# The placing product of a gated recurrence: four matmuls of 64 columns, or two of 128 over masked values

## The diff under test

The keys are masked by the parity of the head alone (two products of 1024 elements in place of four), the values by the half of the heads (two products of 2048 elements, into a new tile), so that one matmul a quarter covers both head halves: 128 moving columns, two matmuls in place of four. VectorE now waits for the values, in place of TensorE; the values' load of a chunk follows the masking of two chunks before, and is paced by earlier steps.

```diff
--- before.py
+++ after.py
@@ -1154,7 +1154,7 @@
     sb, _ = alloc(nc, ctx, "rcm_")
-    return {"same4": sb("same4", [P, J, RN]), "row_heads": sb("row_heads", [P, P // J, HH * TWO]),
+    return {"same4": sb("same4", [P, J, RN]), "row_heads": sb("row_heads", [P, P // J, HH * TWO]), "own_half": sb("own_half", [P, HH]), "own_first": sb("own_first", [P, TWO]),
             "same_n": sb("same_n", [P, RN]), "own": sb("own", [P, J]), "own_two": sb("own_two", [P, TWO]),
             "own_rows": sb("own_rows", [P, J])}
@@ -1178,8 +1178,8 @@
     with layer_scope(nc) as ctx:
         sb, sem = alloc(nc, ctx)
         w_qk, wv, c_qk, cv, wa, a_log, dt_b = (w[n] for n in ("w_qk", "wv", "c_qk", "cv", "wa", "a_log", "dt_b"))
-        same4, row_heads, same_n, own, own_two, own_rows = (
-            masks[n] for n in ("same4", "row_heads", "same_n", "own", "own_two", "own_rows"))
+        same4, row_heads, same_n, own, own_two, own_rows, own_half, own_first = (
+            masks[n] for n in ("same4", "row_heads", "same_n", "own", "own_two", "own_rows", "own_half", "own_first"))
         wa_rep, a_exp = sb("pr_wa_rep", [P, HH, J, RN]), sb("pr_a_exp", [P, HH])
         head_sum, spread = sb("pr_head_sum", [P, J, REP]), sb("pr_spread", [P, UNITS, J, RN])
         sg = sb("pr_sg", [P, UNITS, T])
@@ -1488,7 +1488,9 @@
                 dve.wait_ge(masks_built, 1)
                 nc.vector.tensor_reduce(out=same_n[:, :], in_=same4[:, :, :].rearrange("p j n -> p n j"), op=ALU.add, axis=AXX)
-                nc.vector.tensor_reduce(out=own_rows[:, :], in_=row_heads[:, :, :].rearrange("p r j -> p j r"), op=ALU.add, axis=AXX)
+                link(nc.vector.tensor_reduce(out=own_rows[:, :], in_=row_heads[:, :, :].rearrange("p r j -> p j r"), op=ALU.add, axis=AXX))
+                nc.vector.tensor_reduce(out=own_half[:, :], in_=own_rows[:, :].rearrange("p (h e) -> p h e", e=TWO), op=ALU.add, axis=AXX)
+                nc.vector.tensor_reduce(out=own_first[:, :], in_=own_rows[:, :].rearrange("p (h e) -> p e h", e=TWO), op=ALU.add, axis=AXX)
                 link(nc.vector.tensor_reduce(out=own[:, :], in_=same4[:, :, :], op=ALU.add, axis=AXX))
                 nc.vector.tensor_reduce(out=own_two[:, :], in_=own[:, :].rearrange("p (i e) -> p e i", e=TWO), op=ALU.add, axis=AXX)
@@ -1638,12 +1640,13 @@
         lean = sb("rc_lean", [P, TC, PAIRS, RN])
         step_m = sb("rc_step_m", [P, 2, TC, PAIRS, TWO, RN])
         q_blk = sb("rc_q_blk", [P, 2, TC, PAIRS, J])
-        k_blk = sb("rc_k_blk", [P, 2, TC, B, HH * TWO, RN], BF16)
+        k_blk = sb("rc_k_blk", [P, 2, TC, B, TWO, RN], BF16)
+        v_blk = sb("rc_v_blk", [P, 2, TC, B, HH, RV], BF16)
         k_lean, v_lean = parts
         state = sb("rc_state", [P, B, RING, HH, RV])
         table = sb("rc_table", [P, 1])
         sq_out = sb("rc_sq_out", [P, 2, TC // TWO, HH, RV])
-        same_n, own, own_two, own_rows = (masks[n] for n in ("same_n", "own", "own_two", "own_rows"))
+        same_n, own, own_two, own_half, own_first = (masks[n] for n in ("same_n", "own", "own_two", "own_half", "own_first"))
         ps = ctx.enter_context(nc.psum_tensor("rc_ps", [P, 8, 512], F32))
         dve_step, sq_in = sem("rc_dve_step"), sem("rc_sq_in")
         row_in = [sem("rc_row_in0"), sem("rc_row_in1")]
@@ -1692,7 +1695,7 @@
             s, t0 = c % 2, c * TC
             for i in range(TWO):
                 if paced:
-                    eng.wait_ge(arg_ps[i], (c - 1) * TC + FIRST + i)
+                    eng.wait_ge(arg_ps[0], (c - 2) * TC + FIRST + i)
                 eng.dma_start(v_lean[HALF * i:HALF * i + KR, s, :, :, :].rearrange("r t b v -> r (t b v)"),
                               bc(vp_d[i, :, :, t0:t0 + TC, :, :].rearrange("a r t b v -> (a r) (t b v)").unsqueeze(0),
                                  PARTS, HROWS, TC * B * RV)).then_inc(values_in[s], 16)
@@ -1724,13 +1727,9 @@
             for c in range(CHUNKS):
                 if c > 0:
                     store(c - 1)
-                if 0 < c < CHUNKS - 1:
-
-                    for b in range(B):
-                        sp.wait_ge(arg_ps[b], last_step(c - 1))
-                    load_values(sp, c + 1, paced=True)
                 if c + 2 < CHUNKS:
                     sp.wait_ge(blk_ready, prepared(c))
+                    load_values(sp, c + 2, paced=True)
                     load_keys(sp, c + 2, paced=True)
                 if c + 3 < CHUNKS:
                     sp.wait_ge(lean_ready, prepared(c + 1))
@@ -1796,8 +1795,11 @@
                 s, at = c % 2, slice(steps.start, steps.stop)
                 dve.wait_ge(keys_in[s], (c // 2 + 1) * KEYS_LD)
-                for r in range(HH * TWO):
-                    last = nc.vector.tensor_scalar(k_blk[:, s, at, :, r, :], k_lean[:, s, at, :, :], own_rows[:, r:r + 1], None, ALU.mult)
+                for e in range(TWO):
+                    nc.vector.tensor_scalar(k_blk[:, s, at, :, e, :], k_lean[:, s, at, :, :], own_first[:, e:e + 1], None, ALU.mult)
+                dve.wait_ge(values_in[s], (c // 2 + 1) * VALUES_LD)
+                for h in range(HH):
+                    last = nc.vector.tensor_scalar(v_blk[:, s, at, :, h, :], v_lean[:, s, at, :, :], own_half[:, h:h + 1], None, ALU.mult)
                 last.then_inc(blk_ready, 1)
             def queries(c):
@@ -1854,16 +1856,13 @@
                 c = t // TC
                 begun = [piece.start for piece in pieces(c)]
-                if t % TC == 0 and b == 0:
-                    pe.wait_ge(values_in[c % 2], (c // 2 + 1) * VALUES_LD)
                 if t % TC in begun and b == 0:
                     pe.wait_ge(blk_ready, prepared(c) - len(begun) + begun.index(t % TC) + 1)
-                for h in range(HH):
-                    for i in range(P // HALF):
-                        at = slice(HALF * i, HALF * (i + 1))
-                        nc.tensor.matmul(ps[at, 2 * b + t % 2, h * RV:(h + 1) * RV],
-                                         k_blk[at, c % 2, t % TC, b, TWO * h:TWO * (h + 1), :].rearrange("r e n -> r (e n)"),
-                                         v_lean[at, c % 2, t % TC, b, :], start=(h == 0), stop=False, skip_group_check=True)
+                for i in range(P // HALF):
+                    at = slice(HALF * i, HALF * (i + 1))
+                    nc.tensor.matmul(ps[at, 2 * b + t % 2, 0:HH * RV].rearrange("p (h v) -> p h v", v=RV),
+                                     k_blk[at, c % 2, t % TC, b, :, :].rearrange("r e n -> r (e n)"),
+                                     v_blk[at, c % 2, t % TC, b, :, :], start=True, stop=False, skip_group_check=True)
             def advance(t, b):
```

## The computation

```python
def step(S, inp):
    k_t, v_t, q_t, d_t = inp
    kn = k_t / (jnp.linalg.norm(k_t, axis=-1, keepdims=True) + EPS_NORM)
    qn = q_t / (jnp.linalg.norm(q_t, axis=-1, keepdims=True) + EPS_NORM)
    retrieved = jnp.einsum('bhnv,bhn->bhv', S, kn)
    delta = v_t - retrieved
    S = jnp.tanh(d_t[..., None, None] * S + kn[..., None] * delta[..., None, :])
    Sq = jnp.einsum('bhnv,bhn->bhv', S, qn)
    out = Sq * (Sq * jax.nn.sigmoid(Sq))
    return (S, out)
```

## The kernel as it stood

| | before |
|---|---|
| time, median of 3 | 1208.83 us (1208.67 to 1209.81) |
| profiled execution, its time | 1206.87 us |
| its span, slowest core | 1204.8 us |
| TensorE matmul busy | 914.2 us (76%) |
| VectorE busy | 755.1 us (63%) |
| ScalarE busy | 542.9 us (45%) |
| advance, matmul passes | x8192, 412.5 us, 228 ns each |
| place, matmuls | x4096, 256.4 us, 192 ns each |
| look-up, matmul passes | x2048, 108.5 us, 276 ns each |
| tanh | x1024, 284.4 us, 278 ns each |
| masked keys on VectorE | x132, 53.9 us, 471 ns each |
| VectorE idle before them, for keys from DRAM | 4.6 us |
| VectorE idle before the row products, for rows | 5.5 us |
| granted TensorE clock, 500 to 1000 us | 0.98 to 1.00 |

### One profiled run, no edit

The page is one execution under the profiler, slowest core; times in us unless marked ns, Lnnn a source line. Parts: engine busy times, 40 slices in busy tenths (PEclk is TensorE's granted clock), DMA queues, the critical chain, the costliest instruction groups (busy, mean ns, idle before and its releaser), DMA issues. The chain is left out here.

```text
span 1204.8 us, 39360 instructions; the slowest of 8 cores (1194.4 to 1204.8 us)
## 1 busy us (share of the span) xinstructions
PE 914.2 (76%) x15494; PEld 632.9 (53%) x15494; DVE 755.1 (63%) x961; ACT 542.9 (45%) x1527; POOL 256.6 (21%) x193
## 2 busy tenths in 40 slices
PE   6586676865782378989888898888888889567775
PEld 2132234632331157777776677676777767245642
DVE  2899962783766376765766667567676671434783
ACT  3775502244556024444444454444444445741244
POOL 5457742564433000000000000000000000122560
PEclk9699897796886689999999999999999999677776
DMA  3000001000029942432333433334344321100000
GB/s 84 1 0 1 1 14 57 1 1 1 1 34 110 115 111 75 98 106 72 99 96 86 108 87 95 97 86 102 86 97 100 85 66 26 23 1 1 1 1 17
DMA packets 89014, 67.46 MB, mean 56 GB/s; under 512 B 73729, under 2 KB 78466, under 8 KB 84610
## 3 DMA queue, kind: packets, MB, share of 16 engines
q1 hardware_dynamic: 82490, 63.72, 24.2%
q10 hardware_dynamic: 6344, 1.23, 0.9%
HBM read 54.44 MB, written 10.49 MB: 54 GB/s over the span
## 5 line engine op out<-in xcount | busy, mean ns | idle before, releaser
L1874 PE MATMUL rc_ps<-rc_state,rc_step_m 64*64 64x64 f32 x8192 | 412.5, 228 | 56.4 <-issue 20.5
L1848 ACT ACTIVATE rc_state<-rc_ps 128x128 f32<-128x128 f32 x1024 | 284.4, 278 | 323.9 <-PE rc_ps L1874 303.4
L1874 PEld LDWEIGHTS rc_ps<-rc_state,rc_step_m 64*64 64x64 f32 x8192 | 340.1, 135 | 139.3 <-issue 137.1
L1864 PE MATMUL rc_ps<-rcp_v_lean,rc_k_blk 64*64 64x64 bf16 x4096 | 256.4, 192 | 18.2 <-issue 9.6
L1864 PEld LDWEIGHTS rc_ps<-rcp_v_lean,rc_k_blk 64*64 64x64 bf16 x4096 | 196.1, 109 | 20.1 <-issue 19.5
L1815 DVE COPY rc_sq_out<-rc_ps 128x512 f32<-128x512 f32 x64 | 44.2, 691 | 203.4 <-PE rc_ps L1891 203.4
L1952 POOL TENSOR_TENSOR po_y<-po_o,po_rms 128x512 f32<-128x512 f32 x4 | 6.3, 1564 | 675.1 <-DVE po_rms L2044 675.1
L1891 PE MATMUL rc_ps<-rc_state,rc_q_blk 128*8 128x128 f32 x2048 | 108.5, 276 | 5.4 <-issue 4.9
L1011 PE MATMUL f_ps<-f_qk,ident 128*128 128x256 f32 x256 | 76.5, 470 | 24.2 <-DVE f_qk L874 24.2
L277 POOL TENSOR_TENSOR ss_prod<-ss_state,ss_c_all 128x512 f32<-128x512 f32 x64 | 80.1, 1279 | 39.1 <-ACT ss_c_all L302 22.1
L715 POOL TENSOR_TENSOR f_pv<-f_s,f_v 128x2048 f32<-128x2048 f32 x16 | 71.9, 4500 | 70.0 <-ACT f_s L769 70.0
(11 more groups left out here) (257 smaller groups left out, 1014.3 us busy)
## 6 DMA issues: line engine op xcount, KB each, us to landing
rc_k_row<-kr_d SPq DMA_DIRECT2D x128, 256.0 KB, 4.0
rcp_v_lean<-vp_d SPq DMA_DIRECT2D x62, 144.0 KB
rcp_k_lean<-kp_d SPq DMA_DIRECT2D x186, 24.0 KB
sq_d<-rc_sq_out SPq DMA_DIRECT2D x128, 32.0 KB
vp_d<-pr_v_parts SPq DMA_DIRECT2D x6, 384.0 KB, 5.0
by_token<-sq_d SPq DMA_DIRECT2D x32, 64.0 KB, 4.0
kp_d<-pr_k_parts SPq DMA_DIRECT2D x8, 192.0 KB, 8.2
prw_cv<-in_L_attn_b_v_conv_w SPq DMA_DIRECT2D x1, 1024.0 KB, 5.5
```

The lines of the kernel that those rows point to most:

```text
L1848: act.activation(state[:, b, (t + 1) % RING, :, :], ps[:, 2 * b + t % 2, 0:HH * RV].rearrange("p (h v) -> p h v", v=RV), ACT.Tanh).then_in ...
L1864: nc.tensor.matmul(ps[at, 2 * b + t % 2, h * RV:(h + 1) * RV], k_blk[at, c % 2, t % TC, b, TWO * h:TWO * (h + 1), :].rearrange("r e n -> r ...
L1874: last = nc.tensor.matmul(ps[at, 2 * b + t % 2, h * RV:(h + 1) * RV], step_m[at, c % 2, t % TC, b * HH + h, :, :].rearrange("p e n -> p (e ...
```

## Measured

Change in run time: -2.9%.

| | before | after |
|---|---|---|
| time, median | 1208.75 us (4 runs, 1206.22 to 1209.81) | 1170.79 us (4 runs, 1169.76 to 1182.19) |
| ratio | | 0.971 (95% interval 0.9649 to 0.9772) |
| span, mean of the 8 cores | 1199.6 us | 1164.9 us |

The kernel is 2.9% faster. The run of 1182.19 us had a lower granted clock on all its cores (0.86 to 0.88, against 0.89 to 0.91 in the other three). The page of after, slowest core: busy time, share and count of each engine; then the costliest groups (line, engine, operation, shapes, count | busy, mean ns | idle before, releaser).

The account below looks back on a forecast made before the run. The prediction took the recurrence, where TensorE and ScalarE hand the state back and forth, as the bound. Undisturbed steps 14 us plus pauses 9 us, minus 1 us, gave 22 us less, 1187 us, shaded to 1190 us, range 1170 to 1208.

Parts of the forecast that it names:

- the pauses are the instruction stream running dry: In the recurrence, about 0.124 us a step is lost in pauses because TensorE's instruction stream runs dry.
- a seventh of 63 us goes, 9 us: In the recurrence, pauses follow TensorE's instruction count; a seventh fewer matmuls and loads saves 9 of 63 us.
- 14 us from the undisturbed steps: In the recurrence, fewer weight loads and matmul starts save 0.055 us for two steps, times 256, 14 us.
- the place ahead of the look-up: TensorE's placing of products before the second batch's look-up takes 0.18 us, of which 0.04 us would be saved.
- the other: TensorE's placing of products between the two batches' advances, where 0.015 us would be saved.
- this wait stays: In the recurrence, the wait of the first batch's step on ScalarE was to stay; no size given.
- Two masks of 2048 elements: On VectorE, these replace two of 1024, at 0.9 us each: 0.85 us more a chunk, for which it has room.
- the first chunk costs about 1 us: At the first chunk, which now also waits for its values, VectorE's extra work shows, about 1 us.
- moving the values' load costs nothing: Loading the values earlier was to add no time.
- The slower end: Longer matmuls and weight loads delay the next advance 0.03 us a place; first chunk waits: about 1222 us; slower, chance 0.09.

## Afterwards

### Why the prediction was right in its direction and too small in its sum

The main cause of the measured outcome: TensorE takes its instructions in blocks of 256, which arrive as packets of 16 KB about every 5 us in the recurrence; the blocks often come late, TensorE then pauses, and the change takes a seventh of the instructions away. The pauses (what two steps take beyond their median, where that is over 60 ns) fell from 59.4 to 33.7 us, 25.7 us of the 36.4 us that the recurrence got shorter; the undisturbed steps gave the other 10.7 us. Two runs show it. With the changed place kept, but 8 tiny matmuls of one column added to every two steps in an idle moment, the pauses went back to 68.8 us and the kernel to 1214.18 us. With the changed place cut into four matmuls again and all else as changed, they went to 60.6 us and the kernel to 1210.59 us.

Point by point, against the forecast of 1190 us (range 1170 to 1208) and the measured 1170.79 us, which lies just inside the range:

- That the pauses are the instruction stream running dry: right for most of them. On the first core 50 of 55 gaps of over 0.45 us between weight loads end 1.0 to 1.75 us after an instruction packet has landed, and with the instructions put back elsewhere the pauses came back.
- That the pauses follow the number of instructions, so that a seventh of 63 us goes, 9 us: this is the step that failed, and it carries the miss: 25.7 us went. They follow it more than in proportion. There were 116 blocks and are 100, and that alone would leave 59.4 x 100/116 = 51.2 us. But a block also lasts longer, 4.58 us before and 5.21 us after (the recurrence without its pauses, 531.6 us for 116 blocks and 520.9 us for 100), and the mean pause a block fell from 0.51 to 0.34 us. Fewer blocks give 8.2 us, shorter pauses 17.5 us, and the second term was missing from the sum. I read it so: a pause is the time by which a block comes later than TensorE has used up the one before, so a block that lasts longer is late less often. No run isolates that, and it isn't one fixed arrival time: a block lasts 0.63 us longer, and the mean pause fell by 0.17 us alone. More idle time to hide pauses in isn't the reason: with half of the removed matmuls put back (those of the batch ahead of the look-up) TensorE's short idle times were nearly those of the changed kernel (42.3 and 43.2 us), and the pauses 51.0 us; a block lasted 4.84 us there (523.0/108), and the mean pause was 0.47 us.
- 14 us from the undisturbed steps, 0.04 us in two steps at the place ahead of the look-up and 0.015 us at the other: the size was near, 10.7 us by the recurrence less its pauses (0.038 us for two steps by the median), the place of it wrong. From the place to the look-up it is 0.18 us before and after; cutting only that batch's place into four again cost 0.012 of the 0.038 us. The half of the cycle without a look-up takes 0.97 us before and 0.98 us after: there the first batch's step waits for its tanh, and I had said that this wait stays.
- Two masks of 2048 elements at an estimated 0.9 us each, for which VectorE has room: they took 0.75 us each, and no wait of TensorE on them showed beyond the first chunk. That the first chunk costs about 1 us: the first tanh came 1.8 us later. VectorE now waits 8.9 us for the first values; before, TensorE itself had waited 8.6 us for them.
- That moving the values' load costs nothing: no cost showed. With that and the masks kept and only the matmuls cut again, the recurrence took 591.9 us, before the change 591.0 us.
- The slower end, longer matmuls that hold the next advance back: it did not come (its 1222 us lay outside the range I gave, too). The second batch's advance starts 0.31 us after the first's, where it was 0.32 us.

That about half of the pauses come from the other transfers is shown too: in the kernel before with its row loads cut to a sixteenth from the third chunk on, and TensorE's instructions untouched, the pauses fell from 59.4 to 30.2 us and the kernel to 1174.55 us (one run). Nearly all that went were pauses right behind a chunk's row loads, 31.2 us before and 5.3 us then. What makes the other half isn't known. The change did not work by less traffic: the DMA engines are as busy after it (0.41 from 600 to 700 us, 0.37 before).

### What to carry to other kernels

Where an engine runs many short instructions in an unrolled loop, compare the rate at which it uses them with that of the instruction packets: here 256 last 4.6 us. An idle time put down to "issue", without a releaser and at no fixed instruction of the step, that ends a near-constant time after such a packet has landed, is a sign of that wait. Here an instruction less was then worth more than its own time, and one more cost more, even in an idle moment; fewer, wider matmuls, and less other DMA traffic, both helped.

### What the runs showed of the hardware

- Removing a seventh of the instructions removed 43% of the pauses (59.4 to 33.7 us).
- 2048 matmuls of one column with their weight loads, put where TensorE was idle, cost 43 us in all (1170.79 to 1214.18 us, from runs on two chips whose times of before were 1208.75 and 1204.89 us; 47 us if each is set against before on its own chip). By one execution of each, 35.1 us were pauses and 8.1 us undisturbed time.
- A packet's own time hardly moved, 1.15 to 1.09 us, when the other traffic was cut from 37% to 17% of the DMA engines (600 to 700 us), nor did the time from its landing to the next weight load (median 1.47 to 1.45 us), while the pauses halved: the hold-up lies ahead of the packet.
- 31.2 of the 59.4 us of pauses before lay in the two of a chunk's eight two-step distances right behind its row loads; with row loads of a sixteenth they held 5.3 us.
